# A graph-attention kernel: each 132-column mask matmul written as two of 66 columns

### What does this kernel compute?

```python
h_prime = (x @ weight.T).reshape(n, heads, f_out)
alpha_src = jnp.sum(h_prime * att_src, axis=-1)
alpha_dst = jnp.sum(h_prime * att_dst, axis=-1)
C = alpha_src[None, :, :] + alpha_dst[:, None, :]
adj_t = adj_matrix.T[..., None]
tau = adj_t * jnp.exp(jnp.maximum(0.2 * C, C))
tau_sum = jnp.sum(tau, axis=1, keepdims=True)
att_weights = tau / tau_sum
z = jnp.einsum('mnh,nhf->mhf', adj_t * att_weights, h_prime)
x = _layernorm(x + z.reshape(n, heads * f_out) + bias, axis=-1)
```

### Which lines change?

Every mask matmul is issued as two: columns 0 to 65 and columns 66 to 131 of the same values, against the same 128x128 mask, into the same PSUM columns. The flag that starts a bank stays on the first half alone. The adjacency matmuls are untouched.

```diff
 for h in range(H):
     o = (h % 2) * VA
-    nc.tensor.matmul(psum[:, 2 * j + h // 2, o:o + VA], masks[:, r, h, t, js],
-                     vals_am[:, n, h, :], start=first and h % 2 == 0, stop=False,
-                     skip_group_check=True)
+    for s in range(0, VA, VQ):
+        nc.tensor.matmul(psum[:, 2 * j + h // 2, o + s:o + s + VQ],
+                         masks[:, r, h, t, js], vals_am[:, n, h, s:s + VQ],
+                         start=first and h % 2 == 0 and s == 0, stop=False,
+                         skip_group_check=True)
```

### What does the profiler show before the change?

One profiled execution on the slowest core, in us unless ns is written; L12 is line 12 of the kernel. 1 busy time (PEld: TensorE's weight loads), 2 busy tenths in 40 slices (PEclk: granted clock), 3 DMA queues, 4 the chain that ended last, 5 costly groups with the idle time before them and its releaser, 6 DMA issues.

```text
span 1659.1 us, 57124 instructions
## 1 busy us (share of the span) xinstructions
PE 1502.9 (91%) x24712; PEld 1494.1 (90%) x24712; DVE 1602.6 (97%) x2717; ACT 1404.9 (85%) x2274; POOL 436.7 (26%) x319
## 2 busy tenths in 40 slices
PE   4566799898999989998999999999999989989897
PEld 4466799898999989998999999999999989989897
DVE  3899999999999999999999999999999999999997
ACT  2765599898998989899898989998898988989893
POOL 1755213131231312132222213222131412223030
PEclk8788899999999999999999999999999999999999
DMA  9223739477583948758394865939486593948551
GB/s 192 32 19 27 72 28 78 54 56 89 39 93 27 78 53 59 86 40 95 26 78 55 62 81 40 97 26 79 55 64 75 41 102 22 88 45 71 41 44 24
DMA packets 154765, 100.85 MB, mean 61 GB/s; under 512 B 3312, under 2 KB 151424, under 8 KB 152448
## 3 DMA queue, kind: packets, MB, share of 16 engines
q0 software_dynamic: 133120, 67.12, 56.8%
q1 hardware_dynamic: 21376, 29.70, 5.2%
HBM read 293.80 MB, written 4.33 MB: 180 GB/s over the span
## 4 chain that ended last, share of the span: by engine, by line
DVE 59%; PE 25%; issue 12%; ACT 2%; DMA 1%; DVEq 1%; POOL 0%; SPq 0%; POOLq 0%; ACTq 0%
DVE masks_raw L581 40%; PE psum L745 16%; DVE masks_raw L594 16%; PE psum L750 8%; ACT masks_raw L436 2%; DVE vals_am L565 1%; DVE bn L614 1%; DVE q_tmp L604 0%; DVE masks_raw L515 0%; DMA drow<-first_dst_scores_dram 0%; PE psum L713 0%; DVE mv L619 0%; DMA vals_am<-in_xT_dram 0%; DVEq L591 0%; DVEq L577 0%
## 5 line engine op out<-in xcount | busy, mean ns | idle before, releaser
L745 PE MATMUL psum<-vals_am,masks_raw 128*128 128x132 f16 x16384 | 1475.9, 223 | 136.5 <-DVE masks_raw L594 76.4
L436 ACT ACTIVATE masks_raw<-drow,s_steep 128x512 fp8e4<-128x512 f32 x2120 | 1324.7, 709 | 189.2 <-PE psum L750 188.4
L745 PEld LDWEIGHTS psum<-vals_am,masks_raw 128*128 128x128 fp8e4 x16384 | 1140.4, 98 | 139.7 <-issue 139.5
L750 PE MATMUL psum<-vals_a,adj 128*128 128x132 f16 x8192 | 1157.1, 223 | 0.0
L581 DVE TENSOR_SCALAR masks_raw<-drow,s_neg 128x512 fp8e4<-128x512 f32 x1960 | 952.0, 556 | 7.3 <-issue 5.9
L750 PEld LDWEIGHTS psum<-vals_a,adj 128*128 128x128 fp8e4 x8192 | 650.5, 98 | 4.5 <-issue 4.5
L594 DVE TENSOR_TENSOR masks_raw<-masks_raw,adj 128x2048 uint16<-128x2048 uint16 x512 | 611.1, 1233 | 10.3 <-ACTq L476 7.8
L297 POOL DMA_DIRECT2D adj<-in_adj_dram x128 | 179.6, 1404 | 448.6 <-PE psum L750 430.4
L307 POOL TENSOR_TENSOR q_tmp<-q_tmp,ab 128x1056 f32<-128x1056 f32 x15 | 32.0, 2135 | 368.9 <-DVE q_tmp L604 368.9
L335 POOL TENSOR_SCALAR rstd<-mv 128x4 f32<-128x4 f32 x16 | 6.7, 417 | 187.4 <-DVE mv L619 148.5
L327 POOL TENSOR_TENSOR y<-q_tmp,den_inv 128x512 f32<-128x512 f32 x15 | 17.2, 1147 | 141.5 <-DVE den_inv L609 141.5
(11 more groups left out here) (68 smaller groups left out, 180.1 us busy)
## 6 DMA issues: line engine op xcount, KB each, us to landing
adj<-in_adj_dram POOLq DMA_DIRECT2D x128, 512.0 KB, 11.8
drow<-dst_scores_dram SPq DMA_DIRECT2D x15, 1024.0 KB, 7.1
vals_am<-in_xT_dram SPq DMA_DIRECT2D x8, 512.0 KB, 4.9
x_res<-in_x_dram SPq DMA_DIRECT2D x16, 256.0 KB, 4.0
out_dram<-y SPq DMA_DIRECT2D x16, 256.0 KB, 3.6
drow<-first_dst_scores_dram SPq DMA_DIRECT2D x1, 1024.0 KB, 6.4
dst_scores_dram<-d_tr SPq DMA_DIRECT2D x1, 128.0 KB, 6.5
w_nat<-in_L_gnn_weight_dram SPq DMA_DIRECT2D x1, 64.0 KB, 1.9
```

The source lines that it names most:

```text
L436: last = nc.scalar.activation(masks[:, g % RING, h, t, :].rearrange("p (j m) -> p j m", j=MB), drow[:, k, :, h, :], ACT.Sigmoid, scale=STE ...
L745: nc.tensor.matmul(psum[:, 2 * j + h // 2, o:o + VA], masks[:, r, h, t, js], vals_am[:, n, h, :], start=first and h % 2 == 0, stop=False, ...
L750: last = nc.tensor.matmul(o, adj8[:, g // UNIT % AU, g % UNIT, t, js], vals_a[:, n, 2 * a:2 * a + 2, :], start=False, stop=final, skip_gro ...
```

### What were the times without the change?

| | |
|---|---|
| time, median of 2 runs | 1660.32 us (1659.87 to 1660.76) |
| span of the profiled execution | 1659.1 us |
| TensorE matmul busy | 1502.9 us (91%), 24712 matmuls |
| TensorE weight load busy | 1494.1 us (90%), 24712 loads |
| VectorE busy | 1602.6 us (97%) |
| ScalarE busy | 1404.9 us (85%) |
| GpSimd busy | 436.7 us (26%) |
| chain that ended last | VectorE 59%, TensorE 25%, issue 12% |
| mean granted TensorE clock | 0.959 of full speed (2.4 GHz) |

### What was expected?

TensorE was taken to bound plain stretches, VectorE the slow ones; 57 to 123 us of added matmul time, about a quarter absorbed by VectorE, left some 75 us, so 1660 becomes 1735 us, 8 in 10 between 1680 and 1990.

### Faster or slower?

Change in run time: +17.5%.

The changed kernel takes 1951.4 us (1943.75 to 1959.06, two runs) against 1660.32 us: 17.5% slower, ratio 1.1752 with a 95% interval of 1.1642 to 1.1861. That is 291 us more.

A forecast was written before the change was run, and what follows sets the result against it.

The forecast's parts named there:

- TensorE would set the pace in plain stretches: Per group of source tiles: TensorE's 96 matmuls cost 5.62 us, VectorE's compares 5.44 us (eight) or 5.0 (seven).
- VectorE's slow stretches: Where GpSimd's arithmetic and the chunk's tail stretch VectorE's compares, VectorE is last, absorbing about a quarter of the added cost.
- a half takes 31 to 33 ns: Each 66-column mask matmul: 27.5 ns streaming covers most of load and issue; a mask takes 62 to 66 ns, was 58.5.
- The sum of some 75 us: Whole kernel: added TensorE time left after VectorE's slow stretches absorb about a quarter, taking 1660 to 1735 us.
- 57 to 123 us: Added TensorE time over 256 groups if all shows: 3.5 to 7.5 ns on 64 masks, 0.22 to 0.48 us a group.
- issue for a fixed cost per matmul: TensorE's matmuls: 3.5 ns of each 58.5 is fixed; load and issue fit in some 40 ns even at half clock.
- Sustained issue of 320 instructions a group: The large risk on TensorE: at 40 ns per 66-column matmul, a group is 6.99 us and the kernel about 1,980 us.

### Why was the prediction wrong?

The cause of the slowdown is the supply of TensorE's instructions. Splitting raised its loads and matmuls from 192 to 320 a group of source tiles (there are 256 groups). They come in pieces of 256 instructions through the DMA engines. A piece is now used up in 4.7 us instead of 7.5, and while transfers of the adjacency fill those engines the next one often comes later than that, so TensorE stops between pieces: 116 times for 180.5 us in all, half of these stops over 1.4 us, where the unsplit kernel has 4 of 4.0 us. With the adjacency transfers cut to an eighth, and every split matmul kept, the kernel took 1720.5 us instead of 1951.4, with one such stop of 0.56 us. The unsplit kernel with the same cut took 1638.5 us instead of 1660.3.

How often the end of a piece is a stop, where the DMA engines' share over the 4 us ahead of it (the time of the packets that start there, over the time of 16 engines) was above 0.8. Counted behind the first turn of the loop over chunks of destinations:

| kernel | a piece lasts | such ends | stops there |
|---|---|---|---|
| unsplit | 7.5 us | 97 | 4 |
| masks of heads 0 and 1 split | 5.8 us | 124 | 37 |
| all masks split | 4.7 us | 123 | 106 |

In the kernel with all masks split, none of the 123 ends with a share under 0.3 was a stop.

- **That TensorE would set the pace in plain stretches, so that a cost on it shows: right, and more than was said.** With light transfers the split cost 82 us, which is all of the 82 us by which its matmuls step slower. A quarter was forecast to vanish in VectorE's slow stretches, and nothing did.
- **That a half takes 31 to 33 ns, its extra weight load all but hidden: right.** A mask cost 5 ns more as two halves (forecast 3.5 to 7.5), so a half takes 31.8 ns, and a group at full rate 5.94 us (forecast 5.84 to 6.10). The loads did not limit. The Trainium skill, "TensorE: Matmul & The Clock Gate", section "Back-to-back issue gap", gives N / 2.4 + 2.5 ns for an isolated matmul, an estimate of 30 ns for 66 columns; the 31.8 ns that the trace gives for a half with its load are close to it. For a stream of pairs of load and matmul the same section gives some 81 ns at 128 columns; here such a pair takes 58.5 ns at 132 columns, and the measurement decides.
- **The sum of some 75 us, 1735 us in all: right only for a kernel whose instructions arrive in time.** That kernel was measured: with light transfers the split cost 82 us and the time was 1720.5 us. (The sum's own terms, the middle of 57 to 123 us less a quarter, give 68 and not 75.)
- **The step that failed was to take issue for a fixed cost per matmul.** The sum asked what one instruction takes to start and not whether 320 a group can be brought up. "Sustained issue of 320 instructions a group" stood there as a risk, priced as 40 ns for every half and about 1,980 us. That the time came out near this, and inside the range of 1680 to 1990 us, was luck: no half took 40 ns; they took 31.8, and TensorE stood still between pieces. The term for late instructions was missing from the sum: it is 209 us, by the difference of the split's cost with full and with light transfers (291 - 82).
- **What the 209 us consist of.** In the profiled executions, which are 298 us apart, TensorE's idle time grew by 163 us: 177 more between pieces, 4 less at the turns of the loop, 10 less on VectorE's masks. Its busy time grew by 135 us, 53 more than the slower step explains. The clock accounts for about that: it was granted at 0.940 on average instead of 0.959, which between the levels of 2.4 and 1.2 GHz means 235 us at the lower one instead of 136, an estimate of 50 us of lost work. The rows show it fall behind long stops: after the one of 3.73 us that ended at 679.42, the clock over the next 30.68 us was 0.91.
- **Could the profile before have told?** In good part. The instruction queue stood on its page (3.65 MB), the DMA share over 5 us reached 1.20 (from 850) and 1.10 (from 855), and there were stops on issue of 0.5 us among the dozen. The life of a piece, 7.5 us, was to be had from 58.5 ns a matmul, and the split's 4.7 us from the forecast. What no row told was how late a piece comes under load. Together the runs give an estimate: half of the stops were over 1.4 us at 4.7 us a piece and over 0.8 us at 5.8, so a piece that was waited for came 6 to 7 us after the one ahead of it had begun to be used (4.7 + 1.4 and 5.8 + 0.8).

The Trainium skill, "Runtime: NRT & Kernel Launch", section "Instruction fetch mechanics", says that instructions are refilled in blocks of 16 KiB, 256 instructions, over the sequencer's own DMA queue, and calls the crossing of a block mostly hidden. The 256 and the queue agree with this trace (256 and 512 instructions between stops, 16 KB packets). That the crossing is hidden holds for the unsplit kernel but for 4 stops, and for the split one while the DMA engines rest; under full adjacency transfers it does not, and the measurement decides: 116 of its 129 stops on issue are at such a crossing.

What stays open: why the packet of a piece starts late. It is not moved more slowly, since the packets of the instruction queue take 0.96 us (median) with full transfers and 0.98 us with light ones, but whether it waits in the queue of a DMA engine behind adjacency packets, or is asked for late, no row tells. The runs changed only how much was transferred. Padding the unsplit kernel with bare wait instructions, to lengthen its stream without splitting, did not settle anything, since the waits alone took it to 4156 us.

### What carries over to other kernels?

When a change multiplies the instructions of an engine, work out how long 256 of them last, and read what the DMA engines do meanwhile: in this kernel, beside transfers that filled the engines, 7.5 us a piece was nearly safe (4 stops at 97 ends of pieces), 5.8 us was marginal (37 at 124) and 4.7 us stopped the engine again and again (106 at 123). Stops on "issue" in the middle of a run of matmuls, at whole multiples of 256 instructions and each ended 1.2 to 1.6 us after a packet of the instruction queue, are the mark of it. In these runs fewer, longer instructions or lighter transfers took them away. Price such a risk apart from the cost per instruction, because it does not grow in proportion: half the splits brought 67 of the 291 us, and once half of the slower step's 82 us is taken off, 26 us from late pieces, where all the splits brought 209.

### What did the runs show of the hardware beyond that?

- **The turn of the loop has a stop of its own.** At every turn of the chunk loop TensorE stands still, for 2.8 to 4.7 us in the kernels with full and with light transfers (3.55 us at 690.15 in the kernel before, 3.16 us at 504.83 in the split kernel with light transfers). It too ends behind a packet of the instruction queue: at 504.83 the packet ran from 501.97 to 502.91, 0.3 us after the stop began. In every kernel here the end of such a packet lies 1.8 to 2.3 us ahead of the first matmul of the turn. Behind many of the turns the matmuls run at half clock for a few microseconds: in the split kernel with light transfers the granted clock was 0.57 from 405.10, where such a stop ends, to 409.00, and in its timeline eight halves and two adjacency matmuls take 0.66 us at 407.94 and 0.37 us from 409.06.

```profile
407.94 0.64 PE L747 MATMUL psum<-vals_am,masks_raw 128*128 128x66 f16 x8
408.40 0.41 PE L753 MATMUL psum<-vals_a,adj 128*128 128x132 f16 x2
408.60 0.62 PE L747 MATMUL psum<-vals_am,masks_raw 128*128 128x66 f16 x8
409.06 0.28 PE L753 MATMUL psum<-vals_a,adj 128*128 128x132 f16 x2
409.18 0.41 PE L747 MATMUL psum<-vals_am,masks_raw 128*128 128x66 f16 x8
409.43 0.28 PE L753 MATMUL psum<-vals_a,adj 128*128 128x132 f16 x2
```

- **A wait on an event long past is not free on TensorE.** Two wait instructions behind each mask matmul, and one more wait on the next weight load, took the step of six matmuls from 0.351 to 0.93 us. With these gaps the clock stayed at its lower level for nearly the whole kernel, though the records call the matmuls 97% busy:

```profile
PE 4015.7 (97%) x24712; PEld 2314.1 (56%) x24712; DVE 1542.5 (37%) x2717; ACT 1412.9 (34%) x2274; POOL 320.5 (8%) x319
...
PEclk6555555555555555555555555555555555555555
```

- **A second load of the same weights is nearly free.** Each mask loaded twice, for two matmuls of 66 columns instead of one of 132 (40960 loads and matmuls instead of 24576), cost 5 ns a mask more.
